# A last attention step of its own with the last row's feed-forward tiles in it, and the second feed-forward tile one slot later

## The diff under test

The loop ends one step earlier, and the last step has a form of its own (`final`). It leaves out the projections of q and k, the normalisation, the loads and the first units of a row to come, and the store of the row to mid. The eight tiles of the last row read and write `resid` in place. Each has buffers of its own, in parts of memory that are free by then, and a PSUM bank that it waits for; tile 4 uses the buffers of the steps' tiles. They begin at slots 28, 29, 31, 35, 36, 38, 40 and 42 of that step, and `TAIL_LEAD` moves the layer norm and the first quantisation of each by a slot. The semaphores `var`, `xq` and `hq` are merged in one count for each stream. In every step from the second row on the second tile begins at slot 20 instead of 19, so a step has one slot more of overlap with the next (`SLOTS` 37 instead of 36); the last output projection stays at slot 36.

```diff
-SLOTS = UNITS + 4
+SLOTS = UNITS + 5
...
-FFN0 = (3, 19)
-FFN0_TAIL = (0, 1, 2, 3)
-TAIL_SLOTS = DN_SLOT + 4
+FFN0 = (3, 20)
+TAIL_AT = (28, 29, 31, 35, 36, 38, 40, 42)
+TAIL_LEAD = (1, 1, 0, -1, -1, -1, -1, -1)
+TAIL_SLOTS = TAIL_AT[-1] + DN_SLOT + 1
...
-PROJ_SLOT = (25, 29, 33, SLOTS)
+PROJ_SLOT = (25, 29, 33, SLOTS - 1)
...
-            with eng.Fori(1, B) as b:
+            with eng.Fori(1, B - 1) as b:
                 with eng.Fori(0, G - 1) as g:
                     one(Step(b, g, True, False), Step(b, g + 1, True, False))
                 one(Step(b, G - 1, True, True), Step(b + 1, 0, True, False))
+            with eng.Fori(0, G - 1) as g:
+                one(Step(B - 1, g, True, False), Step(B - 1, g + 1, True, False))
+            one(Step(B - 1, G - 1, True, True, final=True), None)
...
-                for slot in range(HEAD, SLOTS + 1):
+                for slot in range(HEAD, TAIL_SLOTS if step.final else SLOTS + 1):
                     for part in parts:
                         part(step, slot)
-                        if slot >= UNITS:
+                        if slot >= UNITS and not step.final:
                             part(following, slot - UNITS)
...
+        def tail_sets():
+
+            r0, r1 = (packed(rot[:, k].rearrange("p k t -> p (k t)")) for k in range(2))
+            tb = (sin_t[:, FF:FF + D], cos_t[:, 0:FFP], sin_t[:, 0:FF], cos_t[:, FFP:FFP + STAT_W])
+            a0, a1, a2 = (packed(arena[:, k * 1664:(k + 1) * 1664]) for k in range(3))
+            vv = packed(v[:, :, :].rearrange("p t c -> p (t c)"))
+            return ((r0, halves(qs[:, 0:2, 0:FFP]), 0), (r1, halves(kh[:, 0:2, 0:FFP]), 1), (tb, halves(kl[:, 0:2, 0:FFP]), 2),
+                    (a0, halves(qs[:, 2:4, 0:FFP]), 3), (main[:3] + main[4:5], hqT[:, :, :, :], 7), (a1, halves(kh[:, 2:4, 0:FFP]), 4),
+                    (a2, halves(kl[:, 2:4, 0:FFP]), 5), (vv, halves(xT[:, 0, :, 0:FFP]), 6))
...
+        def ffn_tiles(s, slot):
+
+            if s.ffn:
+                for m in range(2):
+                    yield streams[m], s.nf, slot - FFN0[m]
+            if s.final:
+                for t in range(NT):
+                    yield tail[t], t // 3, slot - TAIL_AT[t]
...
+            def final_step(s):
+                for half in range(2):
+                    place(s.qkv(1), 1, half)
+                for m in range(2):
+                    ffn_store(s.b - 1, 2 * s.g + m, m, s.nf)
+                for t in range(NT):
+                    sp.wait_ge(tail[t].sig.fin, t // 3 + 1)
+                    settle(sp)
+                    sp.dma_start(out[s.b, t * P:(t + 1) * P, :], resid[:, t, :]).then_inc(t_out, 16)
...
-            for j in range(NT // 4):
-                for k in range(4):
-                    ffn_store(B - 1, 4 * j + k, k, tail_count(k, j))
-                    if j == 0:
-                        ffn_load(B - 1, 4 + k, k)
...
-            for j in range(2):
-                for slot in range(-1, TAIL_SLOTS):
-                    for k, stream in enumerate(tail):
-                        if not begun(k, j, slot - FFN0_TAIL[k]):
-                            ffn_piece(stream, tail_count(k, j), slot - FFN0_TAIL[k])
```

More of the change, by code:

```diff
@@ L120 @@
         CHAIN.setdefault(_slot, []).append((_kind, _k))
-LINKED = [e for _slot in sorted(CHAIN) for e in CHAIN[_slot] if e not in (("ln", 2), ("qx", Q_OPS - 1), ("qh", Q_OPS - 1))]
+LINKED = [e for _slot in sorted(CHAIN) for e in CHAIN[_slot]]
 LINKS = len(LINKED)
+VAR, XQ, HQ = (LINKED.index(e) + 1 for e in (("ln", 2), ("qx", Q_OPS - 1), ("qh", Q_OPS - 1)))
 QKV0 = {1: 0, 0: UNITS // 2}
@@ L281, in seq_program, with __init__ @@
         mid_out = [sem(f"mid_out{c}") for c in range(4)]
-        f_in = [sem(f"f_in{k}") for k in range(4)]
-        f_out = [sem(f"f_out{k}") for k in range(4)]
+        f_in = [sem(f"f_in{k}") for k in range(2)]
+        f_out = [sem(f"f_out{k}") for k in range(2)]
         PLACED = 16 * 2 * 12
         class Step:
-            def __init__(self, b, g, ffn, last, first=False):
-                self.b, self.g, self.ffn, self.last, self.first = b, g, ffn, last, first
+            def __init__(self, b, g, ffn, last, first=False, final=False):
+                self.b, self.g, self.ffn, self.last, self.first, self.final = b, g, ffn, last, first, final
+                self.turn = last and not final
                 self.n = b * G + g
@@ L338, in __init__ @@
             def __init__(self, k):
-                self.link = sem(f"f{k}_link")
-                self.var = sem(f"f{k}_var")
                 self.rstd = sem(f"f{k}_rstd")
-                self.xq = sem(f"f{k}_xq")
                 self.xt = sem(f"f{k}_xt")
@@ L350, in __init__ @@
                 self.up = sem(f"f{k}_up")
-                self.hq = sem(f"f{k}_hq")
                 self.ht = sem(f"f{k}_ht")
@@ L358, in seq_program, with __init__ @@
         class Stream:
-            def __init__(self, sig, load, xf, xn, h, qtmp, hqT, stats, bank, before=None):
+            def __init__(self, sig, load, xf, xn, h, qtmp, hqT, stats, bank, link, before=None, tile=None):
                 self.sig, self.load, self.xf, self.xn, self.h, self.qtmp, self.hqT = sig, load, xf, xn, h, qtmp, hqT
-                self.bank, self.before = ps[:, bank, :], before
+                self.bank, self.before, self.tile = ps[:, bank, :], before, tile
+                self.lead = 0 if tile is None else TAIL_LEAD[tile]
+                self.link = link
                 n = FF // BLK
@@ L366, in __init__ @@
                 self.st, self.mv, self.rstd = stats[:, 3 * n:3 * n + 6], stats[:, 3 * n + 6:3 * n + 8], stats[:, 3 * n + 8:3 * n + 9]
-        signals = [Signals(k) for k in range(4)]
+        signals = [Signals(k) for k in range(5)]
+        f_link = [sem(f"f_link{k}") for k in range(2)]
+        t_link = [sem(f"t_link{t}") for t in range(NT)]
+        t_out = sem("t_out")
         main = (xn, h[:, :], qtmp[:, :], hqT[:, :, :, :], fstats[:, :], 7)
-        streams = [Stream(signals[0], 0, xf[:, 0, :], *main), Stream(signals[1], 1, xf[:, 1, :], *main, before=signals[0])]
@@ L374, in spare @@
[L374 to L391, removed]
+        streams = [Stream(signals[0], 0, xf[:, 0, :], *main, f_link[0])]
+        streams.append(Stream(signals[1], 1, xf[:, 1, :], *main, f_link[1], before=streams[0]))
+        def halves(operand):
+            return operand.rearrange("p a (k t) -> p a k t", t=P)
+        def packed(words):
+            return words[:, FFP + FF - D:FFP + FF], words[:, 0:FFP], words[:, FFP:FFP + FF], words[:, FFP + FF:FFP + FF + STAT_W]
@@ new lines, in seq_program @@
+        tail = [Stream(signals[2 + t % 3], None, resid[:, t, :], *words[:3], operand, words[3], bank, t_link[t],
+                       before=streams[1] if t == 4 else None, tile=t) for t, (words, operand, bank) in enumerate(tail_sets())]
+        TAIL_N = B * G - 1
+        def ffn_tiles(s, slot):
[5 more added lines that the diff above has]
+                    yield tail[t], t // 3, slot - TAIL_AT[t]
@@ L393, in fw_load, with before_f, linked, chain_of @@
+        def before_f(st, f):
+            return TAIL_N - G if st.tile is not None else f
+        def linked(st, f, k):
+            return (LINKS * f if st.tile is None else 0) + k
+        def chain_of(st, slot):
+            return [e for e in CHAIN.get(slot + st.lead, ()) if e[0] != "qh"] + [e for e in CHAIN.get(slot, ()) if e[0] == "qh"]
         def fw_load(u):
@@ L521, in ffn_load @@
             def ffn_load(bn, tile, k):
-                sp.dma_start(tail[k].xf, mid[bass.ds(bn, 1), bass.ds(tile * P, P), :].rearrange("b p d -> p (b d)")).then_inc(f_in[k], 16)
+                sp.dma_start(streams[k].xf, mid[bass.ds(bn, 1), bass.ds(tile * P, P), :].rearrange("b p d -> p (b d)")).then_inc(f_in[k], 16)
             def ffn_store(bn, tile, k, count):
@@ L526, in ffn_store @@
                 settle(sp)
-                sp.dma_start(out[bass.ds(bn, 1), bass.ds(tile * P, P), :].rearrange("b p d -> p (b d)"), tail[k].xf).then_inc(f_out[k], 16)
+                sp.dma_start(out[bass.ds(bn, 1), bass.ds(tile * P, P), :].rearrange("b p d -> p (b d)"), streams[k].xf).then_inc(f_out[k], 16)
                 sp.wait_ge(f_out[k], 16 * (count + 1))
@@ L577, in _ @@
             resid_load(0)
+            def final_step(s):
[7 more added lines that the diff above has]
+                    sp.dma_start(out[s.b, t * P:(t + 1) * P, :], resid[:, t, :]).then_inc(t_out, 16)
             def one(s, following):
+                if s.final:
+                    final_step(s)
+                    return
                 if s.last:
@@ L636, in _ @@
             loops(sp, one)
-            sp.wait_ge(pt_ok, NGRP * B * G + GROUP0[HEAD - LAG])
-            for k in (2, 3):
-                ffn_load(B - 1, k, k)
-            for j in range(NT // 4):
-                for k in range(4):
-                    ffn_store(B - 1, 4 * j + k, k, tail_count(k, j))
-                    if j == 0:
```

(104 more changed lines are left out.)

## The program it belongs to

```python
x = x + attn(layernorm(x), W_in, b_in, W_out, b_out)
n = layernorm(x)
gate, up = fp4_linear(n, w_gate), fp4_linear(n, w_up)      # 256 -> 704
x = x + fp4_linear(silu(gate) * up, w_down)                # 704 -> 256

def fp4_quant_dequant(x):                                  # blocks of 16 channels
    scale = max(max(abs(block)) / 6, 1e-12)
    return GRID[searchsorted(MID, abs(block / scale))] * sign(block) * scale
def fp4_linear(x, w): return fp4_quant_dequant(x) @ fp4_quant_dequant(w).T
```

## The kernel as it stood

| what | value |
|---|---|
| time, median of 3 runs | 3442.53 us (3437.18 to 3443.06) |
| the profiled execution | 3437.81 us, span 3436.0 us |
| TensorE (PE) busy | 3048.5 us, 89% |
| VectorE (DVE) busy | 2533.7 us, 74% |
| ScalarE (ACT) busy | 1936.0 us, 56% |
| GpSimd (POOL) busy | 1748.9 us, 51% |
| granted TensorE clock, mean | 0.963 |
| chain that ended last | PE 39%, DVE 28%, SPq 14%, issue 10%, DMA 5% |

### Its profile

How to read it: one execution, slowest core, us unless ns; L and a number is a source line. 1 busy time by engine, 2 the same in 40 slices (tenths; PEclk the granted TensorE clock), 3 DMA queues, 4 the chain that set the end, 5 groups by cost and what they waited for, 6 DMA issues and landing times.

```text
span 3436.0 us, 75890 instructions
## 1 busy us (share of the span) xinstructions
PE 3048.5 (89%) x21871; PEld 2501.4 (73%) x21871; DVE 2533.7 (74%) x5144; ACT 1936.0 (56%) x4756; POOL 1748.9 (51%) x1951
## 2 busy tenths in 40 slices
PE   4999799998999999998999989999899989999855
PEld 3777577877777777777777777777777767777744
DVE  4666667787777867777777876778677786777766
ACT  2666565655665555565566556656556656555511
POOL 4555454564555555455455545555545554554521
PEclk7999899999999999999999999999999999999977
DMA  7333343433333343333443334333433334333310
GB/s 254 101 104 108 104 108 93 104 92 106 105 94 87 103 112 97 94 95 100 114 105 87 97 97 112 90 92 105 112 98 94 93 97 119 97 83 100 100 52 19
DMA packets 226648, 345.69 MB, mean 101 GB/s; under 512 B 56720, under 2 KB 101776, under 8 KB 226320
## 3 DMA queue, kind: packets, MB, share of 16 engines
q1 hardware_dynamic: 226320, 342.07, 36.8%
HBM read 112.21 MB, written 25.17 MB: 40 GB/s over the span
## 4 chain that ended last, share of the span: by engine, by line
PE 39%; DVE 28%; SPq 14%; issue 10%; DMA 5%; ACT 2%; DVEq 1%; POOL 1%; ACTq 0%; POOLq 0%
PE ps L659 7%; PE ps L784 6%; PE ps L767 6%; PE ps L661 6%; PE ps L660 6%; DVE rot L1063 5%; DVE nmax L1097 5%; SPq L519 4%; SPq L518 4%; SPq L517 4%; PE ps L751 3%; PE ps L752 3%; DVE qtmp L1022 2%; DVE h L1026 2%; DMA mid<-resid 1%
## 5 line engine op out<-in xcount | busy, mean ns | idle before, releaser
L1281 POOL TENSOR_SCALAR arena<-arena,rinv 128x128 f32<-128x128 f32 (+7 forms) x1029 | 800.3, 778 | 1483.3 <-DVE rinv L1105 1482.6
L915 ACT ACTIVATE arena<-ps,nmax 128x128 f32<-128x128 f32 (+7 forms) x1029 | 769.9, 748 | 707.1 <-DVE nmax L1097 676.3
L1097 DVE TENSOR_REDUCE nmax<-ps 128x1 f32<-128x128 f32 (+7 forms) x1029 | 765.7, 745 | 407.0 <-PE ps L754 387.9
L938 ACT COPY arena<-ps 128x512 f32<-128x512 f32 (+3 forms) x1538 | 695.4, 485 | 449.7 <-PE ps L767 310.2
L767 PE MATMUL ps<-identf,arena 128*128 128x128 f32 x4610 | 687.2, 276 | 5.0 <-ACT arena L938 3.6
L751 PE MATMUL ps<-kh,qs 128*128 128x384 f32 (+5 forms) x1541 | 565.5, 368 | 107.1 <-ACT arena L915 66.5
L784 PE MATMUL ps<-arena,v 128*64 128x256 f32 (+1 forms) x5120 | 555.2, 363 | 12.3 <-ACT arena L938 12.3
L752 PE MATMUL ps<-kl,qs 128*128 128x384 f32 (+5 forms) x1541 | 533.1, 347 | 0.0
L767 PEld LDWEIGHTS ps<-identf,arena 128*128 128x128 f32 x4610 | 500.8, 143 | 7.1 <-ACT arena L938 4.4
L784 PEld LDWEIGHTS ps<-arena,v 128*64 128x64 f32 x5120 | 345.6, 137 | 199.8 <-issue 31.9
L751 PEld LDWEIGHTS ps<-kh,qs 128*128 128x128 f32 x1541 | 299.7, 194 | 156.7 <-issue 116.3
(11 more groups left out here) (222 smaller groups left out, 5951.6 us busy)
## 6 DMA issues: line engine op xcount, KB each, us to landing
qs<-rot SPq DMA_DIRECT2D x1040, 64.0 KB, 2.0
kh<-rot SPq DMA_DIRECT2D x1040, 64.0 KB, 2.0
kl<-rot SPq DMA_DIRECT2D x1040, 64.0 KB, 2.0
w_in<-win_split SPq DMA_DIRECT2D x65, 512.0 KB, 3.8
w_v<-wv_split SPq DMA_DIRECT2D x33, 512.0 KB, 3.4
w_out<-wout_split SPq DMA_DIRECT2D x33, 512.0 KB, 4.0
resid<-in_x SPq DMA_DIRECT2D x9, 1024.0 KB, 5.9
mid<-resid SPq DMA_DIRECT2D x32, 256.0 KB, 3.4
```

The lines of the kernel that those rows point to most:

```text
L915: act.activation(prob(u, 0, w).rearrange("p (c k) -> p c k", k=chunk), src, ACT.Exp, bias=nmax[:, u % STATS:u % STATS + 1], scale=1.0, acc ...
L938: act.copy(pt_dst(u, j0, nj), ps[:, 4 + tg % 2, 0:nj * P].rearrange("p (j q) -> p j q", q=P)).then_inc(pt_ok, 1)
L1097: dve.tensor_reduce(nmax[:, u % STATS:u % STATS + 1], ps[:, b0:b0 + w // chunk, 0:chunk], axis=AX.XY, op=ALU.max, negate=True).then_inc(ma ...
L1281: pool.tensor_scalar(pr, pr, rinv[:, u % STATS:u % STATS + 1], 1.0, ALU.mult, ALU.mult).then_inc(prob_ok, 1)
```

## On the chip

New time over old: 1.0215, so slower.

| kernel | median us | ratio to the kernel before, 95% interval |
|---|---|---|
| before | 3442.80 (4 runs) | 1 |
| with the change | 3515.54 (3511.92 to 3519.45, 4 runs) | 1.0215 (1.0198 to 1.0233) |

The change makes the kernel slower by 73 us. The forecast was 3372 us.

The account below looks back on a forecast made before the run. Slot order paces the kernel up to the last row, then two rounds of four tiles in the same phase. The end falls from 3436 to 3370 us, 66 less; the later tile gives 5 less: 3372 us, range 3342 to 3402.

Parts of the forecast that it names:

- the second term: In 28 steps, the second tile one slot later spreads the crowded last slots: 5 us less in all, uncertain by 20.
- VectorE's 73.2 us for projections: In the crowded last slots, VectorE waited 73.2 us in 66 pieces for TensorE before it added a projection.
- its 5.1 us for placed tiles: VectorE already waits up to 5.1 us for placed tiles, a caution against the later second tile.
- it holds the DMA queue up behind that tile's store: In steps with the later second tile, its store delays the DMA queue; no separate size given.
- The way to a slower kernel: The later second tile costs each of 28 steps 3 us, 84 us in all: 3460 us; chance of slower 0.03.
- the first term: Last step and the tail behind it: the end falls near 3370 us in place of 3436, 66 us less.
- the lock step of four tiles: Behind attention, two rounds of four tiles in the same phase, 68 and 72 us, VectorE and TensorE working by turns.
- About 80 us of VectorE work: Left after attention, running nearly dense: 92 us with bubbles and the last tile's own chain, in place of 140.
- 10 us saved and 5 added in that step: Last step: 10 us off its path without the next row's work, perhaps 5 us longer from tiles beginning inside it.
- 11 for store and load: Behind attention, the last store to mid, the load back and the wait between them go: about 11 us.
- 48 for the tiles: The last row's eight feed-forward tiles behind attention: 92 us in place of 140.

## Afterwards

### Why the prediction was wrong, and where it was right

The forecast was 3372 us (3342 to 3402) from two terms: the end of the kernel 66 us shorter, the later slot of the second tile 5 us in its favour. Measured were 3515.54 us.

**The step that failed is the second term.** The forecast took the later tile "as 5 us less in all, uncertain by 20". It costs about 121 us, and this is the main cause of the outcome: with the tile put back to slot 19, and all else of the change kept, the kernel took 3391.5 us, 1.5% less than the kernel before, where with the change it takes about 3512.9 in the same session (1.0215 times 3438.95). In the profiled executions the 27 steps that hold a later tile ahead of the last step are 127.7 us longer than before, and 2.0 us longer with the tile put back. The forecast had looked at sums of waits (VectorE's 73.2 us for projections, its 5.1 us for placed tiles) and at where the last slots are crowded. It had not looked at what the tile's pieces stand between in the slots they move to.

**Where it goes in a middle step.** VectorE takes its instructions in program order, as both timelines show. A step begins one unit (one head, 128 queries) in each slot, and the second tile's first quantisation is nine operations in three slots. At slots 19 to 21 it had three of them in slot 19, where the step is paced by other work (the interval between row maxima is 4.2 us with and without them). One slot later, the last three fall between the row maxima of units 22 and 23, which had stood 0.67 us apart and now stand 3.19 us apart. The rotations of q and k behind the second maximum come later, and TensorE, whose scores of unit 25 wait for them, is idle for 1.54 us where it had not been: 35.2 us in 26 pieces from 500 to 3250 us. The three operations take 0.40, 0.43 and 0.42 us where nothing disturbs them, 1.25 us together. Here they take 0.40, 0.75 and 1.38, together 2.5, beside GpSimd operations; the last ended 0.3 us after GpSimd's. In the kernel before it was the first of the three that stood beside a GpSimd operation, with 1.07 us, in a slot that had room for it. With only this quantisation put back the kernel took 3431.2 us in place of 3512.9, and those waits of TensorE were gone: 82 of the 121 us. The tile's products, left at the later slots in that run, cost the other 40. With only the quantisation late, and the rest of the tile at slot 19, the kernel went from 3391.5 to 3453.6 us, but there TensorE waited for the quantised tile itself (109.0 us in 27 pieces), so that this run says little on the way above.

The Trainium skill, "SBUF — State Buffer", section "SBUF: two separate sides", says that a VectorE operation with two SBUF inputs and a GpSimd operation that reads SBUF take turns at one port pair, which each holds for a whole instruction. The trace agrees: the 1.38 us operation has two SBUF inputs, overlaps a 1.44 us GpSimd operation that reads and writes `rot` in SBUF and finishes just behind it, and takes 0.42 us in the kernel before, with GpSimd idle.

**The clock makes it dearer.** In the five slots from the maximum of unit 21 to that of unit 26 the same 68 matmuls take 12.7 us in place of 9.7, at a mean granted clock of 0.79 in place of 1.00: part of them run at 1.2 GHz and not at 2.4. Over all middle steps they take 12.5 in place of 10.3, as the clock of the kernel before dips in some of them too. The engine had idled for 1.49, 0.45 and 1.54 us in the 5.2 us before the longer matmuls begin. The Trainium skill, "TensorE: Matmul & The Clock Gate", section "Part 1: The HAM clock gate", has the clock at one of these two levels, after how busy TensorE was; a projection matmul of 256 columns that takes 0.41 us, and 0.28 a few matmuls later, is what this looks like. Over the whole kernel TensorE's busy time grew by 57.7 us with 75 fewer matmuls. How much of the loss would stay if the clock did not fall was not measured.

**Where it goes at the turn of a row.** The later tile ends later, its store waits on the one queue that also places q and k, and the next step's scores wait for that: 15.2 us in all on TensorE, 2.0 before. With the tile at slot 19 in the last step of each row only, the kernel took 3472.9 us, 40 less than with the change, and 29 of the 51 us that its trace shows came from the steps behind; the store was issued 1.3 us behind the stores ahead of it instead of 7.3 to 8.5, and the wait was gone. The forecast named this way ("it holds the DMA queue up behind that tile's store") and gave it no price.

**The way to a slower kernel was named, too small and too unlikely.** It was put at 3 us in each of 28 steps, 84 us, 3460 us, with a chance of 0.03 for any slower outcome. It is 4.7 us in each of the 27 steps ahead of the last one. That chance was not earned for a shift whose slots had not been read: 2.4 us a step would have used up the 66 us of the first term, and 1.7 the 46.6 that the end gave.

**The first term had the mechanism right and the size too large.** The last step and what stands behind it gain 46.6 us (44.4 with the tile at slot 19), not 66. The store, the load and the lock step of four tiles are gone, and VectorE is busy for 71.2 of the first 78.1 us behind attention. Two sizes were off. About 80 us of VectorE work were to be left behind attention; it is 91.5 (71.2 and 20.3), as at most 11.5 us of the 103.0 that stood there before are hidden in the last step, not 18. And with 12 us of idle time they were to take 92 us; they take 115.2, with 23.7 us of idle time, 16.8 of it in the last 37.1 us, where VectorE works for only 20.3 and the few tiles still open take turns with TensorE. The last step became 6.0 us shorter, where the forecast moved its end from 3282 to 3275. The forecast's own sum does not quite close: 10 us saved and 5 added in that step are 5 and not 7, and with 11 for store and load and 48 for the tiles its terms give 64 us, not 66. These 2 us change nothing in the outcome.

### What to carry to other kernels

Work of little weight moved by one slot in a repeated step must be priced in the slot that it moves to: find the instruction that it will stand in front of on its own engine, and ask who waits for that one. Sums of waits over the kernel don't show it; the intervals between the same instruction of successive units do, and one step of the trace is enough. And when a change is worth something once and touches a loop too, divide its gain by the iterations: here 66 us over 27 steps, 2.4 us, was all that the shift could cost, and the three small operations alone, 82 us, cost 3.0.

### What the runs showed of the hardware that was not expected

- Two idle times of TensorE of 1.49 and 1.54 us, whose ends are 3.7 us apart, with 0.45 us of idle time between them, were followed by about 6 us of matmuls at the lower clock (from the scores at 1030.54 to the projection at 1036.39). Of the 4.4 us by which the five slots grew there, 3.0 are the same matmuls taking longer and 1.4 are added idle time of TensorE; over all 14 middle steps it is 2.2 and 1.6 of 3.8. So the slower matmuls cost more than the stalls ahead of them. The clock also dips without these waits: it was 1.00 in 8 of these 14 stretches of the kernel before and 0.87 in 6; with the change it was 0.78 to 0.80 in 12 and 0.89 in 2; with only the quantisation put back, 1.00 in 9 and 0.87 in 5, although TensorE is idle there for 1.90 us and then for 1.09, ends 3.9 us apart (step at 1102 us, clock 1.00).
- In the changed kernel the first steps of rows 2 to 6, which stand behind the jump back of the loop over rows, take 6.6 to 6.8 us from unit 5 to unit 6; the first steps of row 1, ahead of the loop's first jump, and of row 7, whose code stands outside that loop, take 3.9 and 3.8. The trace names "issue" for the engines' idle time there, that is, nothing that it can show:

```profile
871.00 0.69 DVE L1126 TENSOR_REDUCE nmax<-ps 128x1 f32<-128x512 f32 x1 [2.97 <-issue]
```

  With the tile at slot 19 it is 7.1 to 8.1 in the five of them, against 3.9 and 3.8 in the other two. In the kernel before the jump stands one slot earlier and row 7 is inside the loop, and there the long interval is the one from unit 4 to unit 5, row 7 included: 8.0 to 8.3 us against 4.9 in row 1. The long interval moves with the jump and is gone where there is none, which points at the jump; no run was made on it alone.
